# First attention's exponentials and the hinges in PSUM, and GpSimd splitting all eight experts

### What does this kernel compute?

```python
x = x + xattn0(ln(x), ctx)   # one head, 32 largest of 128 scores kept, softmax, values, Wo
x = x + ffn0(ln(x))          # s = x@Win+bin (64); g = sum_h relu(s*W1_h+b1_h)*W2_h + b2, h < 16; g@Wout+bout
x = x + xattn1(ln(x), ctx)   # 16 heads of 64, softmax, w_out, tanh(gate)
x = x + moe(ln(x))           # softmax gate, best 2 of 8 experts, 128 -> 512 -> gelu -> 128
```

### What does the change do?

- exps_a writes the exponentials into the scores' own PSUM banks; the masked product goes to a tile of its own, maskedA. The negation of the maxima moves from VectorE to ScalarE (Copy with scale -1), and VectorE's first maxima signal a_max directly. The masked products of a pair wait for both exponentials.
- The hinges' scales write to PSUM banks 5, 2 and 3 (two to a bank) and the adds read them there; the sum stays in SBUF in ownB, now one block.
- GpSimd splits all eight experts. New order: diag, expert 0, boA, first bias add, expert 1, second bias add (which waits for the second layer norm), experts 2 and 3, boC, a wait for the third layer norm, expert 4, the 16 normalisations, experts 5, 6, 7. VectorE's split_expert and the semaphore e_split1 go.
- SyncE's queue: experts 0, 1, wv, experts 2, 3, wq, experts 4 to 7, wo (before: expert 0, wv, experts 1 to 7, wq, wo).

```diff
@@ tiles and banks
-        eA = sb("eA", [P, N])
+        maskedA = sb("maskedA", [P, N])
-        ownB = sb("ownB", [P, DVE_H, HALF])
+        ownB = sb("ownB", [P, HALF])
+        SCALED = (5, 2, 3)
-        E_POOL = E - 1
+        E_A, E_B, E_C = 2, 4, 5
@@ block.sync
-            load_expert(0)
+            for e in range(E_A):
+                load_expert(e)
             sp.dma_start(wv[:, :], t["wv"]).then_inc(ld_wv, 16)
-            for e in range(1, E):
+            for e in range(E_A, E_B):
                 load_expert(e)
             sp.dma_start(wq[:, :], t["wq"]).then_inc(ld_wq, 16)
+            for e in range(E_B, E):
+                load_expert(e)
@@ block.gpsimd
+            split_expert(0)
+            pool.wait_ge(ld_rows, 16)
+            pool.wait_ge(a_wvo, 1)
+            own.did(pool.tensor_tensor(boA[:, :], blk(wvo, 1), blk(rows, R_BO), ALU.add))
             own.after()
             add_bias(boA[:, :], J, bias_a)
-            for e in range(3):
+            for e in range(1, E_A):
                 split_expert(e)
+            add_bias(blk(rows, R_BOUT), 2 * J, bias_b)
+            for e in range(E_A, E_B):
+                split_expert(e)
             pool.wait_ge(tg_ok, 1)
             own.did(pool.tensor_scalar(boC[:, :], blk(rows, R_BC), tgate[:, 0:1], 0.0, ALU.mult, ALU.add))
-            add_bias(blk(rows, R_BOUT), 2 * J, bias_b)
-            for e in range(3, E_POOL):
+            pool.wait_ge(xn_ok, 3 * J)
+            for e in range(E_B, E_C):
                 split_expert(e)
             for u in range(2 * UNITS):
...
+            for e in range(E_C, E):
+                split_expert(e)
@@ layer1
-                if e < E_POOL:
-                    pe.wait_ge(e_split, e + 1)
-                else:
-                    pe.wait_ge(e_split1, e - E_POOL + 1)
+                pe.wait_ge(e_split, e + 1)
@@ exps_a
-                act.wait_ge(a_max, p + 1)
+                js = slice(JP * p, JP * (p + 1))
+                act.wait_ge(a_max, JP * (p + 1))
+                act.activation(negA[:, js], top8[:, 0, js, 0], ACT.Copy, scale=-1.0).then_inc(a_neg, 1)
+                act.wait_ge(a_neg, p + 1)
                 act.wait_ge(a_sc, p + 1)
...
-                    act.activation(blk(eA, j), blk(sA, j), ACT.Exp, bias=negA[:, j:j + 1]).then_inc(a_exp, 1)
+                    act.activation(blk(bank(SA[p]), i), blk(sA, j), ACT.Exp, bias=negA[:, j:j + 1]).then_inc(a_exp, 1)
@@ choose
-                    if r == 0:
-                        dve.tensor_scalar(negA[:, s], top8[:, 0, s, 0], -1.0, None, ALU.mult).then_inc(a_max, 1)
...
-                    dve.wait_ge(a_exp, j + 1)
-                    dve.scalar_tensor_tensor(blk(eA, j), blk(work, j), BLANK, blk(eA, j), ALU.is_equal, ALU.mult,
+                    dve.wait_ge(a_exp, js[-1] + 1)
+                    dve.scalar_tensor_tensor(blk(maskedA, j), blk(work, j), BLANK, blk(bank(SA[p]), i), ALU.is_equal, ALU.mult,
@@ hinges
+            def hinge(k):
+                return pair(bank(SCALED[k // 2]), k % 2)
-                scaled[k] = own.did(dve.tensor_scalar(ownB[:, k, :], bank(SB_DVE)[:, 0:HALF], cols[:, C_W1 + h:C_W1 + h + 1],
+                scaled[k] = own.did(dve.tensor_scalar(hinge(k), bank(SB_DVE)[:, 0:HALF], cols[:, C_W1 + h:C_W1 + h + 1],
...
-                    added = own.did(dve.scalar_tensor_tensor(ownB[:, 0, :], ownB[:, k, :], w2, ownB[:, 0, :], ALU.mult, ALU.add))
+                    added = own.did(dve.scalar_tensor_tensor(ownB[:, :], hinge(k), w2, ownB[:, :], ALU.mult, ALU.add))
@@ block.vector, ahead of the first maxima
-            go_on(split_expert(E_POOL), 5)
```

More of the change, by code:

```diff
@@ L209, in build @@
             "a_setup", "a_wvo", "bias_a", "a_k", "a_kc", "a_q", "a_qc", "a_v", "a_vc", "a_s", "a_sc"))
-        a_max, a_exp, a_p, a_t, a_tc, a_o, x_a = map(sem, ("a_max", "a_exp", "a_p", "a_t", "a_tc", "a_o", "x_a"))
+        a_max, a_neg, a_exp, a_p, a_t, a_tc, a_o, x_a = map(sem, ("a_max", "a_neg", "a_exp", "a_p", "a_t", "a_tc", "a_o", "x_a"))
         b_c1, b_diag, b_s, b_r, b_mac, b_g, b_o, bias_b, x_b = map(sem, (
@@ L217, in build @@
             "c_s", "c_max", "c_exp", "c_rec", "c_norm", "c_t", "c_tc", "c_pv", "c_o", "c_out", "bias_c", "x_c"))
-        e_split, e_split1, d_hi, d_lo, d_x32, d_lg, d_lgs, d_gap, d_tanh, d_gate, d_gt, d_gtc, d_b2, d_b2a = map(sem, (
-            "e_split", "e_split1", "d_hi", "d_lo", "d_x32", "d_lg", "d_lgs", "d_gap", "d_tanh", "d_gate", "d_gt", "d_gtc", "d_b2",
+        e_split, d_hi, d_lo, d_x32, d_lg, d_lgs, d_gap, d_tanh, d_gate, d_gt, d_gtc, d_b2, d_b2a = map(sem, (
+            "e_split", "d_hi", "d_lo", "d_x32", "d_lg", "d_lgs", "d_gap", "d_tanh", "d_gate", "d_gt", "d_gtc", "d_b2",
             "d_b2a"))
@@ L271, in _ @@
                                ALU.mult).then_inc(b_diag, 1)
-            pool.wait_ge(ld_rows, 16)
-            pool.wait_ge(a_wvo, 1)
-            own.did(pool.tensor_tensor(boA[:, :], blk(wvo, 1), blk(rows, R_BO), ALU.add))
             def split_expert(e):
@@ L387, in turn_pa @@
                     pe.wait_ge(a_p, j + 1)
-                    pe.transpose(blk(bank(PA[p]), i), blk(eA, j), ident).then_inc(a_t, 1)
+                    pe.transpose(blk(bank(PA[p]), i), blk(maskedA, j), ident).then_inc(a_t, 1)
             def attend(p):
@@ L917, in choose @@
                 js = PAIRS[p]
-                s = slice(js[0], js[-1] + 1)
                 dve.wait_ge(a_sc, p + 1)
@@ L926, in choose @@
                             own.after(blanked[j])
-                        best[j] = own.did(dve.max(top8[:, r, j, :], blk(src, j)))
+                        top = dve.max(top8[:, r, j, :], blk(src, j))
+                        if r == 0:
+                            top.then_inc(a_max, 1)
+                        else:
+                            best[j] = own.did(top)
                     for j in js:
-                        own.after(best[j])
+                        if r == 0:
+                            dve.wait_ge(a_max, j + 1)
+                        else:
+                            own.after(best[j])
                         blanked[j] = own.did(dve.match_replace(blk(work, j), top8[:, r, j, :], blk(src, j), BLANK))
-                    if r == 0:
-                        dve.tensor_scalar(negA[:, s], top8[:, 0, s, 0], -1.0, None, ALU.mult).then_inc(a_max, 1)
-                for j in js:
+                for i, j in enumerate(js):
                     own.after(blanked[j])
-                    dve.wait_ge(a_exp, j + 1)
-                    dve.scalar_tensor_tensor(blk(eA, j), blk(work, j), BLANK, blk(eA, j), ALU.is_equal, ALU.mult,
+                    dve.wait_ge(a_exp, js[-1] + 1)
+                    dve.scalar_tensor_tensor(blk(maskedA, j), blk(work, j), BLANK, blk(bank(SA[p]), i), ALU.is_equal, ALU.mult,
                                              accum_out=sumA[:, j:j + 1]).then_inc(a_p, 1)
@@ L979, in _ @@
                     own.after(scaled[0])
-                    added = own.did(dve.tensor_scalar(ownB[:, 0, :], ownB[:, 0, :], w2, biasB[:, 0:1], ALU.mult, ALU.add))
+                    added = own.did(dve.tensor_scalar(ownB[:, :], hinge(0), w2, biasB[:, 0:1], ALU.mult, ALU.add))
                 else:
                     own.after(max(added, scaled[k]))
-                    added = own.did(dve.scalar_tensor_tensor(ownB[:, 0, :], ownB[:, k, :], w2, ownB[:, 0, :], ALU.mult, ALU.add))
+                    added = own.did(dve.scalar_tensor_tensor(ownB[:, :], hinge(k), w2, ownB[:, :], ALU.mult, ALU.add))
             own.after()
             dve.wait_ge(b_mac, PE_H)
-            dve.scalar_tensor_tensor(gB[:, :], bank(ACCB)[:, 0:HALF], 1.0, ownB[:, 0, :], ALU.mult, ALU.add).then_inc(b_g, 1)
+            dve.scalar_tensor_tensor(gB[:, :], bank(ACCB)[:, 0:HALF], 1.0, ownB[:, :], ALU.mult, ALU.add).then_inc(b_g, 1)
             dve.wait_ge(bias_b, 1)
@@ L1078, in go_on @@
                     next(steps, None)
[L1080 to L1094, removed]
             dve.wait_ge(e_split, E // 2)
```

### What did one profiled run look like?

How to read it: one execution, slowest core, us unless ns; L and a number is a source line. 1 busy time by engine, 2 the same in 40 slices (tenths; PEclk the granted TensorE clock), 3 DMA queues, 4 the chain that set the end, 5 groups by cost and what they waited for, 6 DMA issues and landing times.

```text
span 143.3 us, 3208 instructions; the slowest of 8 cores (140.9 to 143.3 us)
## 1 busy us (share of the span) xinstructions
PE 125.3 (87%) x1136; PEld 100.7 (70%) x1136; DVE 106.1 (74%) x315; ACT 101.9 (71%) x288; POOL 55.4 (39%) x63
## 2 busy tenths in 40 slices
PE   0189987879789779999999769999999999999993
PEld 0067634346325548877879558999999999999992
DVE  0775999859788967956866999387887796746673
ACT  4146995858169284488777767899979889986960
POOL 0060699999999925665445225000000000000000
PEclk9999999999999968999999999999999999999999
DMA  4999999500000000000000000000000000100001
GB/s 135 213 308 302 326 308 352 181 2 5 0 0 0 0 0 0 2 5 2 5 0 2 0 5 0 0 5 0 0 5 2 0 5 0 37 5 2 0 5 37
DMA packets 4208, 8.07 MB, mean 56 GB/s; under 512 B 600, under 2 KB 1120, under 8 KB 4192
## 3 DMA queue, kind: packets, MB, share of 16 engines
q1 hardware_dynamic: 4192, 7.86, 18.1%
HBM read 7.60 MB, written 0.26 MB: 55 GB/s over the span
## 4 chain that ended last, share of the span: by engine, by line
PE 55%; DVE 27%; ACT 7%; DMA 4%; issue 4%; POOL 1%; SPq 1%; DVEq 0%
PE ps L529 6%; PE ps L576 5%; PE ps L530 5%; PE ps L531 5%; PE ps L578 5%; PE ps L577 5%; ACT pr L792 5%; DMA ctxT_sb<-ctxT 4%; PE ps L524 4%; PE ps L462 3%; PE ps L483 3%; DVE xn L893 3%; DVE work L930 3%; PE ps L494 3%; DVE nmax L1012 2%
## 5 line engine op out<-in xcount | busy, mean ns | idle before, releaser
L792 ACT ACTIVATE pr<-ps,nmax 128x128 f32<-128x128 f32 x64 | 22.6, 377 | 12.7 <-DVE nmax L1012 12.7
L314 POOL TENSOR_TENSOR pr<-pr,prec 128x512 f32<-128x512 f32 x16 | 16.6, 1040 | 19.9 <-DVE prec L1020 19.9
L529 PE MATMUL ps<-xhi,w1hi 128*128 128x256 f32 x64 | 19.3, 302 | 0.0
L841 ACT ACTIVATE kT<-ps,cols_sb 128x256 f32<-128x256 f32 x44 | 17.2, 475 | 2.9 <-PE ps L531 2.6
L530 PE MATMUL ps<-xlo,w1hi 128*128 128x256 f32 x64 | 18.0, 282 | 0.0
L531 PE MATMUL ps<-xhi,w1lo 128*128 128x256 f32 x64 | 18.0, 281 | 0.0
L1173 DVE TENSOR_TENSOR kT<-kT 128x1024 f16<-128x1024 f32 x10 | 12.2, 1225 | 7.3 <-ACT kT L855 7.3
L576 PE MATMUL ps<-w2hi,kT 128*128 128x128 f16 x88 | 15.4, 220 | 0.1
L578 PE MATMUL ps<-w2hi,kT 128*128 128x128 f16 x88 | 15.3, 219 | 0.0
L577 PE MATMUL ps<-w2lo,kT 128*128 128x128 f16 x88 | 15.3, 219 | 0.0
L792 ACT ACTIVATION_READ_ACCUMULATOR pr<-ps,nmax 128x1 f32 x64 | 13.9, 216 | 0.0
(11 more groups left out here) (154 smaller groups left out, 341.8 us busy)
## 6 DMA issues: line engine op xcount, KB each, us to landing
qT<-w SPq DMA_DIRECT2D x8, 256.0 KB, 9.1
w1raw<-w SPq DMA_DIRECT2D x4, 256.0 KB, 10.1
w2raw<-w SPq DMA_DIRECT2D x4, 256.0 KB, 12.2
wk_sb<-wk SPq DMA_DIRECT2D x1, 512.0 KB, 7.4
wv_sb<-wv SPq DMA_DIRECT2D x1, 512.0 KB, 9.1
wq_sb<-wq SPq DMA_DIRECT2D x1, 512.0 KB, 12.6
wo_sb<-wo SPq DMA_DIRECT2D x1, 512.0 KB, 12.8
wa_sb<-wa SPq DMA_DIRECT2D x1, 384.0 KB, 5.1
```

What stands on the lines that cost most here:

```text
L314: pool.tensor_tensor(pv, pv, prec[:, u % 4, :].unsqueeze(2).to_broadcast([P, 4, P]), ALU.mult).then_inc(c_norm, 1)
L529: pe.matmul(dst, wh, ah, start=True, stop=False)
L792: ins = act.activation(blk(pr[:, u % 4, :], a), blk(bank(u % 4), a), ACT.Exp, scale=-1.0, bias=nmax[:, u % 4, a:a + 1], accum_out=psums[:, ...
L841: act.activation(hid[s % 3][:, c, :], bank(L1[c])[:, 0:HALF], ACT.Gelu, bias=cols[:, C_MB1 + k:C_MB1 + k + 1]).then_inc(d_g, 1)
```

### How long did it take before?

| | us |
|---|---|
| median of 3 runs | 144.72 (144.35 to 145.33) |
| profiled execution | 145.06 |
| its span, slowest core | 143.3 |
| spans of the eight cores | 140.9 to 143.3 |
| TensorE, VectorE, ScalarE, GpSimd busy | 125.3, 106.1, 101.9, 55.4 |

### Did it help?

The kernel now needs 3.5% less time.

The ratio of the changed kernel's time to that of the kernel before is 0.965 (95% interval 0.961 to 0.969). On the 144.72 us of before that is 139.6 us. The forecast was 142.2 with a range of 138.2 to 145.6: the sign is right, the time lies in the range, and the gain is twice what I forecast, 5.1 us instead of 2.5. The profiled execution took 139.42 us with a span of 137.6.

The account below looks back on a forecast made before the run. Bound: VectorE, then TensorE, on the path, with VectorE held by GpSimd instructions. Span 143.3 - 1.15 - 1.4 - 0.55 - 1.8 - 1.6 + 4.0 = 140.8 us, plus 1.42 = 142.2 us; range 138.2 to 145.6.

Parts of the forecast that it names:

- First attention and hinges, -2.55: Start to the sum into gB: stalls go with PSUM operands, -1.15 us in first attention and -1.4 us in hinges.
- Third norm and eighth expert, -2.35: From gB to first maxima: norms freed of GpSimd, -0.55 us; VectorE's five split instructions gone, -1.8 us.
- Clock, -1.6: First to third maxima: TensorE's idle time during VectorE's split goes, and the clock fall with it; -1.6 us (0 to -1.8).
- Experts 6 to 8, +4.0: After the last normalisation: GpSimd's three late splits hold VectorE's small instructions, delaying TensorE; +4.0 us (0 to +4.6).
- the 2.57 in hand: Experts' start: time from the second low half's end, 97.67, to TensorE wanting it at 100.24, in us.
- my lower bound of 0: Least loss from the late splits, because no row showed a low half beside GpSimd.
- +3.1 at least: Late splits' least loss in us if the skill's rule holds VectorE's instructions with both inputs in SBUF.
- the front: Terms ahead of the experts' stage: first attention, hinges, third norm, eighth expert and clock; forecast gain 6.5 us.
- rival 2: Experts' start: VectorE slips between GpSimd's instructions, so the late splits hide; 138.2 us, chance 0.18.
- The third: Hinges: rival that PSUM operands are dear, scales at twice the price, 1.9 us; 144.1 us, chance 0.10.
- The first, a fall of the clock in the experts' stage: Rival: TensorE idles between about 100 and 105 and the clock falls, 1.6 us; 143.8 us, chance 0.20.
- The fourth: Late splits: rival that GpSimd holds VectorE for all fifteen instructions, costing 10.2 us; 148.4 us, chance 0.09.

Follow-up runs that it names:

- psum_only: Kernel before with only exponentials and hinges in PSUM (negation on ScalarE), old order and splits: 143.4 and 143.5 us; mean full-clock span 139.3 against 142.1 before.
- order_only: Changed kernel with exponentials and hinge scales back in SBUF, new order and negation on ScalarE kept: mean span 138.1 us against 142.1 before.
- vector_splits_one: Changed kernel with the eighth expert split by VectorE again ahead of the first maxima, GpSimd splitting two at the end: full-clock span 140.2 us.
- four_late: Changed kernel with expert 5 also split behind the normalisations, four at the end: full-clock spans 139.1 to 141.7 us.

### Why was the prediction right, and where it was wrong?

*First attention and hinges, -2.55.* Measured -2.43 between the slowest cores of the two, with the bound where I put it: gB waits for TensorE, fill 6 starts at 21.97 (22.15 forecast) waiting for ScalarE's copy. psum_only and order_only show that up to gB the operands bring most, and that the parts overlap.

*Third norm and eighth expert, -2.35.* Measured -2.34. vector_splits_one puts 2.05 of it on the split.

*Clock, -1.6.* Measured -1.57. Both other kernels that split on VectorE (psum_only, vector_splits_one) show the fall on some cores behind the split. That TensorE's idle time there brings it about is an inference from this; no run changed that idle time alone, and core 0 of before idled the same 1.81 us and kept its clock.

*Experts 6 to 8, +4.0: the step that failed.* It said that "each" of eleven instructions waits for one of ten GpSimd instructions, 8.54 us of waits. The mechanism is right (gd, gm, g and gw are held), the size wrong: 3.66 us in six places on core 1, 3.2 on core 2. Three things were left out. An instruction waits only for what remains of the one in flight, and two instructions of 0.1 us can pass behind one wait (g: 1.19 for two), though not always (gm: 1.79 for two). The second low half was held on no core and the first on six of eight, by 0.4 to 1.1 us; where they were not, GpSimd waited for them. Then 0.56 us was idle time in any case and the 2.57 in hand took most of the rest. So 0.5 to 0.7 reached the span: on cores 0, 1, 4 and 6 through the low halves, on the others through the combine, which was no term of the sum. That is near my lower bound of 0, for which I gave as reason only that the row was missing. The "+3.1 at least" that the prediction drew from the Trainium skill's rule did not come either, because it took one whole wait for each instruction along with it.

*The span to the time.* The term missed by 3.5 us, the front gave back 0.3 (6.2 for 6.5), so the span was 3.2 below the forecast; by the ratio the time is 2.6 below it, as 139.6 lies 2.0 us above the span and not 1.42. That the time is inside the range is owed to its lower end, which was rival 2's, and not to the forecast's own term.

*The rivals.* The second (late splits hide, 138.2) came nearest, at 0.18. The third fell: scales cost the same either way. The first, a fall of the clock in the experts' stage, did not happen with three late experts; on core 0 of four_late it did. The fourth's price did not come, but part of its mechanism did: the low halves stretch GpSimd, and on half of the cores the waits reach past the second low half.

### What carries over to other kernels?

Where GpSimd's streaming work lies beside VectorE on SBUF, count not instructions but what is left of the one in flight when each VectorE instruction comes, and set the sum against the slack of the engine that waits for the result: here 3.0 us late against 2.6 in hand cost 0.6. Then do the same for the next result that it waits for, and on more than one core: 2.5 us late cost 0.7 through the combine, and one more expert 2.8. Moving a held operand to PSUM was cheap here, with banks free (0.54 us a scale for 0.53). An engine's gaps, found in the timeline, can take such work one short instruction at a time, as long as none is longer than the gap.

### What did the runs show of the hardware?

- Instructions of two elements per partition can be held as long as large ones: a 128x2 step took 1.22 us beside GpSimd (four_late), 0.16 without. The Trainium skill (SBUF — State Buffer, "Who interferes with whom") has it that whoever comes second waits for the whole of the other, in either direction; the trace agrees, with GpSimd's w2lo at 2.10 us for 1.16 behind a 1.21 us low half.
- Which engine gets in at a boundary between two instructions of the other is only partly shown. On core 1 the low half at 89.89 was served where GpSimd pauses 0.08 us ahead of w2lo (89.94 to 90.02, as it waits for its own w2hi). On core 2 the same low half, 87.85 to 90.15, was served when w1lo ended at 89.06, with no pause behind it, and GpSimd's w2hi took 1.59 us for 0.62. The second low half followed straight on gw, itself held, and was held on none of the eight cores. So a pause is not needed; what decides is open.
- Writing fp32 scales of 128x256 to PSUM costs 0.54 us, to SBUF 0.53.
